# A graph kernel in which one VectorE load fetches 25 window starts, transfers of 125 rows are split in two, and tables are zeroed only on the general path

### What is the reference?

```python
edge_index = jnp.stack([src, dst])
x = _layernorm(x + _L0_gnn_ref(x, edge_attr_48, edge_attr_3, ..., edge_index), axis=-1)
x = _layernorm(x + _L1_gnn_ref(x, edge_index, W1, b1, W2, b2, W3, b3), axis=-1)

# _L0_gnn_ref: unit vectors of the edges
rhat = edge_vec / (jnp.linalg.norm(edge_vec, axis=-1, keepdims=True) + 1e-12)

# _L1_gnn_ref: three times
def gcn_layer(h, W, b):
    h = h @ W
    msg = norm[:, None] * h[row]
    agg = jax.ops.segment_sum(msg, col, num_segments=N)
    return agg + b
```

### What was edited?

Four things. (1) The tables of the general path are zeroed in a function of their own, `clear_tables`, called on that path alone. (2) The constants are requested by ScalarE, ahead of its square root, and no longer by SyncE. (3) Five transfers of 125 rows (targets, edge vectors, units, both block arrays) become two requests each, of 112 and of 13 rows. (4) In `block_sums` VectorE loads the 25 window starts of a chunk into 25 registers with one load, ahead of the chunk's wait, where it loaded one start ahead of each add.

```diff
+SPLIT = (slice(0, 112), slice(112, NP))
...
@@ prepare @@
-                sp.dma_start(dst_nat[:, :], d["dst_cols"].rearrange("g p t -> (g p t)").rearrange("(q e) -> q e", q=NP)).then_inc(loads, 16)
-                sp.dma_start(ev[:, :], d["ev_cols"].rearrange("g p c -> (g p c)").rearrange("(q e) -> q e", q=NP)).then_inc(ev_in, 16)
-                sp.wait_ge(w1_cleared, 5)
-                for to, of in k["loads"]:
-                    sp.dma_start(to, of).then_inc(consts, 16)
-                sp.wait_ge(cleared, 1)
-                for acc, f in zip(d["acc"], ACC_F):
-                    for table in acc:
-                        sp.dma_start(table.rearrange("(p a) f -> p (a f)", p=P), zeros[:, 0:ACC_ROWS // P * f]).then_inc(tables_zero, 16)
+                for some in SPLIT:
+                    sp.dma_start(dst_nat[some, :], d["dst_cols"].rearrange("g p t -> (g p t)").rearrange("(q e) -> q e", q=NP)[some, :]).then_inc(loads, 16)
+                for some in SPLIT:
+                    sp.dma_start(ev[some, :], d["ev_cols"].rearrange("g p c -> (g p c)").rearrange("(q e) -> q e", q=NP)[some, :]).then_inc(ev_in, 16)
...
-                sp.dma_start(d["units"].rearrange("g p c -> (g p c)").rearrange("(q e) -> q e", q=NP), sq[:, :]).then_inc(units_out, 16)
+                for some in SPLIT:
+                    sp.dma_start(d["units"].rearrange("g p c -> (g p c)").rearrange("(q e) -> q e", q=NP)[some, :], sq[some, :]).then_inc(units_out, 16)
...
@@ prepare, ScalarE @@
+                act.wait_ge(w1_cleared, 5)
+                for to, of in k["loads"]:
+                    act.dma_start(to, of).then_inc(consts, 16)
                 act.wait_ge(squares, 1)
                 nc.scalar.activation(rnorm[:, :], norm[:, :], ACT.Sqrt).then_inc(norms, 1)
@@ place_blocks @@
-                    sp.dma_start(dst[:, :], d["dst_blocks"]).then_inc(dst_in, 16)
-                    sp.dma_start(src[:, :], d["src_blocks"]).then_inc(src_in, 16)
+                    for some in SPLIT:
+                        sp.dma_start(dst[some, :], d["dst_blocks"][some, :]).then_inc(dst_in, 16)
+                    for some in SPLIT:
+                        sp.dma_start(src[some, :], d["src_blocks"][some, :]).then_inc(src_in, 16)
@@ block_sums, VectorE @@
                     chunk = s * 2 + i
+                    v.load(firsts, k["block_i"][0:1, bass.ds(chunk * CG, CG)])
                     for b in range(CG):
                         g = chunk * CG + b
-                        base = v.value_load(k["block_i"][0:1, bass.ds(g, 1)], min_val=0, max_val=N - WA)
+                        base = v.snap(firsts[b], min_val=0, max_val=N - WA)
                         if b == 0:
                             v.wait_ge(used, (chunk + 1) * QUARTERS)
                         at_least(v, added, g)
                         nodes = agg[0:rows, bass.ds(base, WA)]
                         nc.vector.tensor_tensor(nodes, nodes, bank[i][0:rows, b * WA:(b + 1) * WA], ALU.add).then_inc(added, 1)
+                firsts = [v.alloc_register(f"dense{layer}_first{b}") for b in range(CG)]
                 over_pairs(v, step)
@@ the general path @@
+                    clear_tables(nc, d)
                     count_subs(nc, d, k, "rest", HIDDEN, AGAIN)
                     message_pass(nc, d, k, 0)
```

More of the change, by code:

```diff
@@ L157, in prepare @@
         rnorm = c.sb("rnorm", [NP, E // NP])
-        zeros = c.sb("zeros", [P, ACC_ROWS // P * ACC_F[0]])
         first = c.sb("first", [NP, R])
@@ L176, in prepare @@
         ps = c.banks()
-        loads, made, cleared, tables_zero = (c.sem(x) for x in ("loads", "made", "cleared", "tables_zero"))
+        loads, made = (c.sem(x) for x in ("loads", "made"))
         bases_out, bases_in, norms, units_out = (c.sem(x) for x in ("bases_out", "bases_in", "norms", "units_out"))
@@ L206, in _ @@
                 sp.wait_ge(units, 1)
-                sp.dma_start(d["units"].rearrange("g p c -> (g p c)").rearrange("(q e) -> q e", q=NP), sq[:, :]).then_inc(units_out, 16)
+                for some in SPLIT:
+                    sp.dma_start(d["units"].rearrange("g p c -> (g p c)").rearrange("(q e) -> q e", q=NP)[some, :], sq[some, :]).then_inc(units_out, 16)
                 sp.wait_ge(bases_in, 32)
                 sp.wait_ge(consts, 16 * len(k["loads"]))
-                sp.wait_ge(tables_zero, 16 * sum(len(a) for a in d["acc"]))
-                sp.wait_ge(units_out, 16)
+                sp.wait_ge(units_out, 32)
             @block.gpsimd
@@ L218, in _ @@
                 nc.gpsimd.memset(k["W"][0][:, :], 0.0).then_inc(w1_cleared, 1)
-                nc.gpsimd.memset(zeros[:, :], 0.0).then_inc(cleared, 1)
                 nc.gpsimd.memset(k["ones"][:, :], 1.0).then_inc(made, 1)
@@ L232, in _ @@
                 link = linker(v, dve)
-                v.wait_ge(loads, 16)
+                v.wait_ge(loads, 32)
                 dst_g = dst_nat[:, :].rearrange("q (j e) -> q j e", j=R)
@@ L257, in _ @@
                 nc.vector.tensor_tensor(bad[:, :], bad[:, :], bad_t[:, :], ALU.add).then_inc(bad_ready, 1)
-                v.wait_ge(ev_in, 16)
+                v.wait_ge(ev_in, 32)
                 link(nc.vector.tensor_tensor(sq[:, :], ev[:, :], ev[:, :], ALU.mult))
@@ L1704, in _, with clear_tables @@
                 over_buckets(pe, step)
+def clear_tables(nc, d):
+    with Scope(nc, "tables") as c:
+        zeros = c.sb("zeros", [P, ACC_ROWS // P * ACC_F[0]])
+        cleared, tables_zero = (c.sem(x) for x in ("cleared", "tables_zero"))
+        with nc.Block() as block:
+            @block.gpsimd
+            def _(pool):
+                nc.gpsimd.memset(zeros[:, :], 0.0).then_inc(cleared, 1)
+            @block.sync
+            def _(sp):
+                sp.wait_ge(cleared, 1)
+                for acc, f in zip(d["acc"], ACC_F):
+                    for table in acc:
+                        sp.dma_start(table.rearrange("(p a) f -> p (a f)", p=P), zeros[:, 0:ACC_ROWS // P * f]).then_inc(tables_zero, 16)
+                sp.wait_ge(tables_zero, 16 * sum(len(a) for a in d["acc"]))
 def table_sums(nc, d, k, second):
@@ L1892, in _ @@
                     link = linker(v, dve)
-                    v.wait_ge(dst_in, 16)
+                    v.wait_ge(dst_in, 32)
                     link(nc.vector.tensor_scalar(first[:, :], dst[0:1, :].rearrange("o (g t) -> o g t", t=TA)[:, :, 0], float(N - WA), None, ALU.min))
@@ L1899, in _ @@
                     nc.vector.tensor_copy(k["iota_k"][:, :], count_k[:, :])
-                    v.wait_ge(src_in, 16)
+                    v.wait_ge(src_in, 32)
                     link(nc.vector.tensor_scalar(pair[:, :], src[:, :], (NA - 1) / 2, 1.0 / NA, ALU.subtract, ALU.mult))
```

### What did one profiled run look like?

How to read it: one execution, slowest core, us unless ns; L and a number is a source line. 1 busy time by engine, 2 the same in 40 slices (tenths; PEclk the granted TensorE clock), 3 DMA queues, 4 the chain that set the end, 5 groups by cost and what they waited for, 6 DMA issues and landing times. The chain is left out here.

```text
span 13047.7 us, 240819 instructions
## 1 busy us (share of the span) xinstructions
PE 9354.9 (72%) x53568; PEld 5308.0 (41%) x53568; DVE 8694.8 (67%) x20030; ACT 3754.5 (29%) x10332; POOL 6265.3 (48%) x6290
## 2 busy tenths in 40 slices
PE   0776676776677755588889999998834547998655
PEld 0444444444444444344444444444433224444423
DVE  5388888888888889899987676667686113111211
ACT  0355555555555530133332333233200000000000
POOL 0077777777777740377777777777700000000000
PEclk9988888888888876788875555555556778998776
DMA  3733333333333333222221111111134653553464
GB/s 127 192 95 97 96 97 93 97 97 96 97 97 97 93 108 111 67 75 75 77 62 44 43 44 44 43 44 43 40 131 182 265 235 131 194 196 118 184 271 180
DMA packets 1116005, 1460.04 MB, mean 112 GB/s; under 512 B 476529, under 2 KB 949850, under 8 KB 1061388
## 3 DMA queue, kind: packets, MB, share of 16 engines
q1 hardware_dynamic: 912710, 1365.28, 31.6%
q0 software_dynamic: 202624, 88.67, 3.1%
HBM read 1078.67 MB, written 374.33 MB: 111 GB/s over the span
## 5 line engine op out<-in xcount | busy, mean ns | idle before, releaser
L923 POOL DMA_INDIRECT table<-send_msg,send_idx x3125 | 3092.5, 990 | 1046.7 <-issue 900.5
L1288 POOL DMA_INDIRECT table<-send_msg,send_idx x3125 | 3065.0, 981 | 1051.7 <-issue 791.9
L961 PE MATMUL send_joined<-send_hot_k,send_hot_p 125*125 125x500 bf16 x5000 | 1423.0, 436 | 1185.7 <-ACT send_stage L1033 708.7
L1333 PE MATMUL send_joined<-fc_w,send_hT 49*128 49x320 f32 x6250 | 1977.9, 682 | 94.6 <-DVE send_prod L1489 93.3
L1993 DVE TENSOR_TENSOR aggT<-aggT,dense_bank 128x20 f32 x2400 | 422.7, 176 | 2202.1 <-DVE aggT L1993 1508.3
L1500 DVE TENSOR_REDUCE send_msg<-send_prod 128x32 f32<-128x640 f32 x1250 | 1225.6, 981 | 783.9 <-DMA table<-send_msg,send_idx 783.9
L1977 PE MATMUL dense_bank<-dense_ring,terms 125*64 125x500 fp8e4 x9600 | 1199.7, 409 | 648.0 <-DVE aggT L1993 618.7
L961 PEld LDWEIGHTS send_joined<-send_hot_k,send_hot_p 125*125 125x125 bf16 x5000 | 746.0, 158 | 1912.0 <-issue 1682.0
L1489 DVE TENSOR_TENSOR send_prod<-send_joined,send_xrow 128x640 f32<-128x640 f32 (+2 forms) x1430 | 1261.0, 882 | 125.9 <-issue 79.9
L1103 DVE TENSOR_SCALAR send_hot_k<-iota_k,send_keys 125x1000 bf16<-125x1000 f16 x2500 | 1271.1, 551 | 0.0
L1333 PEld LDWEIGHTS send_joined<-fc_w,send_hT 49*128 49x128 f32 x6250 | 1006.4, 285 | 631.0 <-issue 432.2
(11 more groups left out here) (301 smaller groups left out, 11656.0 us busy)
## 6 DMA issues: line engine op xcount, KB each, us to landing
dense_ring<-counts SPq DMA_DIRECT2D x384, 1562.5 KB
counts<-send_stage SPq DMA_DIRECT2D x160, 1250.0 KB, 5.9
bucket_planes<-table SPq DMA_DIRECT2D x200, 560.0 KB
table<-send_msg,send_idx POOLq DMA_INDIRECT x6250
send_prods<-products SPq DMA_DIRECT2D x3125, 30.6 KB
send_ea<-in_ea_t SPq DMA_DIRECT2D x1250, 72.0 KB
send_ea<-in_ea_t SPq DMA_DIRECT2D x1250, 48.0 KB
products<-products_stage SPq DMA_DIRECT2D x50, 937.5 KB
```

Of the source, the lines that this page charges most:

```text
L923: pool.indirect_dma_start(rows, bass.IndirectOffsetOnAxis(ap=idx[:, slot, t:t + 1], axis=0), msg[:, slot, t, at:msgw], None).then_inc(land ...
L961: mm = nc.tensor.matmul(block_ps[:, half, :], hot_p[:, half_slot, t, 0:QA], hot_k[:, half_slot, t, half * HALF:(half + 1) * HALF], start=( ...
L1288: pool.indirect_dma_start(rows, bass.IndirectOffsetOnAxis(ap=idx[:, slot, t:t + 1], axis=0), msg[:, slot, t, :], None).then_inc(landed[slo ...
L1333: nc.tensor.matmul(joined[:, t % 4 if narrow(s, odd) else t, 0:nin * nout], hT[own, slot, t // 2 * P:(t // 2 + 1) * P], w2[own, :], start= ...
```

### How fast was the old version?

| | before |
|---|---|
| median of 3 runs | 13050.34 us (13050.32 to 13052.34) |
| profiled execution | 13049.63 us, span 13047.7 us |
| PE / DVE busy over the span | 72% / 67% |
| ACT / POOL busy over the span | 29% / 48% |
| DMA, mean over the span | 112 GB/s |
| L1993, adds of the windows | 2400, 422.7 us busy, 2202.1 us idle before them |
| L1977, matmuls of the counts | 9600, 1199.7 us busy, 648.0 us idle before them |
| L1993, first and last add | start at 10014.1 and 12973.2 us |

### What happened to the run time?

Run time went down by 4.7%.

The changed kernel takes 12441.47 us (median of 4 runs, 12431.66 to 12443.80) against 13050.91 us (4 runs of the kernel before on the same chip): a ratio of 0.9531, 95% interval 0.9515 to 0.9548, or 609 us less. The profiled execution took 12439.82 us with a span of 12437.9 us.

What follows compares the result with a forecast made beforehand. In the first and third sums the counts' transfers were to bind, at 16.5 us a chunk. Start 60 + first and third sums 450 + second sum 12 = 522 us less, or 12528 us, shaded to 12550, range 12470 to 12700.

Steps and rivals of the forecast that it cites:

- The main cause: First and third sums: a register load makes each add wait 0.68 us; one load of 25 saves 450 us in all.
- The limit that follows: First and third sums after the change: counts' transfers bind, 6.4 MB a chunk at 411 GB/s, 15.6 us, say 16.5.
- The 22 us that were taken off the forecast gain at the end: Whole kernel: the summed forecast of 12528 us was shaded to 12550 us.
- The second sum: Second of the three sums: TensorE is busy 400 us of 400, so only its last adds give, 12 us.
- The start: Start of the kernel: split transfers run two to three times as fast, saving about 60 us.
- The three terms: Start: VectorE's chain starts 21 us earlier, the units' store gives some 24 us, the block loads 15 us.
- the zeroing was hidden: Start: zeroing the tables was hidden behind VectorE's chain; no gain of its own was counted.
- The way to end slower: First and third sums: 25 registers filled singly, 28 us a chunk, 13280 us; chance of slower by over 0.2% 0.025.

### Why was the prediction right in direction and too small?

**The main cause was right and is shown.** In the first and third graph sums a register load stood ahead of each of 800 adds, and VectorE's adds held TensorE, which could not fill the bank: TensorE waited 618.7 us for them. Replacing the 25 loads of a chunk by one, with nothing else changed, took the kernel from 13053.7 to 12492.7 us, 561 us of the 609 us. Adds went from 0.85 to 0.31 us apart and a chunk from 23.8 to 15.0 us. Per add the load took 0.30 us of VectorE's queue, and a register operation and a check behind it 0.21 us more. VectorE also stood still for 3.6 to 4.0 us behind the branch of each turn of the loop in the first sum, about 0.3 us in the changed kernel, where the loop is shorter; that it waited for its code there is likely, but no run tested it alone.

**The limit that follows was named rightly: the counts' transfers.** After the change TensorE waits for counts after each quarter, and the DMA share is 1.01. The Trainium skill ("DMA: Bandwidth & Descriptors", Latency and other measured facts) gives a floor of about 600 ns for a `tensor_load`. This case's trace does not agree: a load of one register took 0.30 us (297 to 334 ns in 2400 loads), half of that.

**The step that failed is the size of that limit.** The forecast took 411 GB/s from a window at the very beginning of the first sum, got 15.6 us a chunk, and then put 0.9 us on top for no measured reason. The stage runs at 426 GB/s: 6.4 MB at that rate are 15.0 us, and a chunk takes no longer than that. It also rounded the saving per chunk down to 7 us. Measured are 276.6 us for the first sum and 269.0 us up to the end of the third, 546 us where 450 us were forecast. These 96 us are the miss. Over 64 chunks the 0.9 us are 58 us of it, the rate 38 us and the rounding 19 us, and some 17 us went the other way, as the sums gained a little less than 64 times the 8.8 us of a steady chunk. The 22 us that were taken off the forecast gain at the end made the miss larger, and the start, forecast 9 us too large, made it smaller.

**The second sum** was to give only its last adds, 12 us; it gave 12.8 us, and TensorE is busy for 400 us of 400 as before.

**The start** was to give about 60 us and gave 51.5 us up to the first sum; 47.2 us of that are there when the block loads have landed, and the other 4 us are less than executions of one kernel differ by. That the split does it is shown: with the transfers of 125 rows whole again and all else changed, the kernel took 12496.5 us, 55 us above the changed one. The three terms were each somewhat too large: 21, 24 and 15 us forecast, 18.2, 18.6 and 10.4 us measured. The first could not be taken from the transfer alone: VectorE waited only 13.9 us for the edge vectors, 0.6 us after the change, and what it then gained beyond that came from the targets, which landed 4.9 us earlier. The whole transfers use less than a third of the DMA engines (share 0.29 to 0.33, 122 to 134 GB/s). By the Trainium skill ("DMA: Bandwidth & Descriptors", Why a DMA increments its semaphore by 16 and not by 1) such a transfer runs on the largest number of engines up to 16 that divides its rows, which is 5 for 125 rows, 16 for 112 and 13 for 13; the share of 5/16, 0.31, agrees. How many engines the two pieces ran on was not read.

```profile
30.00:51.00 21.00, 0.58 (x2) 0.49 (x2) 7.07 (x9) 0.00 (x0) 0.00 (x0) 1.00 0.31 129
...
120.00:140.00 20.00, 0.00 (x0) 0.00 (x0) 0.00 (x0) 0.00 (x0) 0.00 (x0) 1.00 0.31 134
```

These are windows of the kernel before, while it loads the edge vectors and while it stores the units (last three columns: clock, DMA share, GB/s). The split store did not reach the rate of the dense loads:

```profile
88.00:95.00 7.00, 0.00 (x0) 0.00 (x0) 3.66 (x15) 0.00 (x0) 0.00 (x0) 1.00 0.88 302
95.00:100.00 5.00, 0.00 (x0) 0.00 (x0) 0.00 (x0) 0.00 (x0) 0.00 (x0) 1.00 1.09 399
100.00:104.00 4.00, 0.00 (x0) 0.00 (x0) 0.00 (x0) 0.00 (x0) 0.00 (x0) 1.00 0.76 173
```

These are windows of the changed kernel. The store ends there at about 104 us, and some 4 us pass before the next stage's first request.

**That the zeroing was hidden** holds for the total: with it back in the changed kernel the time was 12442.4 us against 12441.5 us. Put back ahead of most of the constants, it was not hidden at its place, where it delayed ScalarE's square root and the store by 12.2 us; the first message pass was shorter by 14.8 us in that execution, for a reason that stays open. In the kernel before, the zeros were requested only from 57.7 us on and moved while VectorE worked on the units until 106 us, which is the overlap that the forecast had in mind.

**The way to end slower** was that the 25 registers are filled one after another at 0.67 us each, ahead of all adds, 28 us a chunk. That a load takes time for each register is so; the price and the place in the chunk were wrong. The load of 25 registers in VectorE's queue of the changed kernel (count, then ns of one, least, median and most; first and last start):

```profile
L2004 DVEq TENSOR_LOAD <-block_i x96: 1848/5602/5640, 9940.2 to 12348.7; - x96
```

A load of one register took 0.30 us, one of two 0.52 us (in a run with two starts to a load, 12458.0 us) and one of 25 takes 5.60 us, so each further register costs 0.22 us, a third of what the rival had assumed. It does not delay the adds, because it stands ahead of the chunk's wait: it runs in the 7.4 us in which VectorE waits for TensorE anyway. It is not free either. In a steady chunk of the first sum 7.7 us of adds and 5.6 us of load leave some 1.4 to 1.7 us of the 15.0 us. One load in four takes only 1.86 us (24 of the 96): those of the first, fifth, ninth chunk and so on, the ones whose 25 starts of 4 bytes begin at a multiple of 16 bytes in the table. Whether that is the reason was not tested.

### What carries over to other kernels?

Where an engine's small operations stand much further apart than they are long, look for a register load ahead of each. One load for many registers still takes time for each of them (0.30 us for one, 5.6 us for 25), but less than as many single loads, and it can be put ahead of a wait instead of between the operations. When one limit is lifted, size the next from a stretch in which it already binds steadily, and add no margin that no row shows. A transfer of 125 rows that shows a DMA share of 0.31 was worth cutting into 112 and 13 rows: the store of 4.8 MB went from 38.1 to 19.4 us up to the next stage's first request.

### What did the runs show of the hardware that was not expected?

A register load occupies VectorE's queue for its own 0.30 us, whether the value is used at once or an add later: with each start loaded one add ahead the adds stood 0.64 us apart, and 0.31 us apart with one load for 25 starts.

The time of a load goes by the registers that it fills, 0.22 us for each further one, and most loads of 25 take 5.60 us but one in four 1.86 us.

The gap at a turn of the add loop is not a constant: 4.77 us in the kernel before, 1.4 us with each start loaded one add ahead and 1.2 us with two starts to a load.

The executions of one kernel differ by 12 us (the changed one) to 22 us (the one before), and a part of that is a race of two engines at the start of the norm stage. In the changed kernel a VectorE operation on 100 elements a partition takes as long as the GpSimd memset that began just ahead of it:

```profile
9853.92 16.10 POOL L2208 MEMSET terms<- 125x19200 bf16 x1 [415.73 <-issue]
9854.13 15.96 DVE L2245 TENSOR_SCALAR norm_rs<-rcount 125x100 f32<-125x100 f32 x1 [5.00 <-issue]
```

With the zeroing back at the start, VectorE came first by 0.10 us and needed 0.21 us:

```profile
9855.28 0.21 DVE L2253 TENSOR_SCALAR norm_rs<-rcount 125x100 f32<-125x100 f32 x1 [5.02 <-issue]
9855.38 16.14 POOL L2216 MEMSET terms<- 125x19200 bf16 x1 [415.92 <-issue]
```

That execution took 12428.3 us, the kernel's other three 12442.3 to 12444.3 us. The Trainium skill ("SBUF — State Buffer", Terms) says of the port pair that VectorE and GpSimd share that it is held for a whole instruction and that the loser is blocked; the 15.96 us against 0.21 us agree. With two starts to a load VectorE was first by 0.07 us and needed 0.21 us as well, but with the one load as the only change it began 0.06 us ahead of the memset and still took 16.22 us, so a start ahead in the trace is not by itself enough. From the start of that operation to the first matmul of the first sum 82.8 and 83.1 us passed in the two executions in which it needed 0.21 us, and 92.8 us in the changed kernel.
